# Moving ScalarE's and GpSimd's side work between the sixteen slots of a fused LoRA and sign-weight kernel

## The edit

ScalarE copies quarter q - 1 of m, in slots 4, 8 and 12, ahead of the slot's copy of the output scale, and waits there for `os` and not for `pre`. TensorE's own wait at t = 1 is dropped, since the copy of the output scale in slot t = 0, for which `os` of slot t = 1 waits, now comes behind the copy of m. The high parts of g move from slots 2, 4, 6 and 8 to slots 9, 10, 13 and 15. GpSimd does the bias of quarters 1 and 2 ahead of the low parts, and the last two low parts and the last bias behind `take_weights`.

```diff
-        GSLOT = {1: 0, 3: 1, 5: 2, 7: 3}
+        GSLOT = {8: 0, 9: 1, 12: 2, 14: 3}
...
                 next_bias(0)
+                next_bias(1)
+                next_bias(2)
                 next_low(0)
                 next_g(2)
                 next_low(1)
                 next_g(3)
-                next_bias(1)
-                next_low(2)
-                next_bias(2)
-                next_low(3)
                 if ahead2:
                     pool.wait_ge(oscale_ok, k.at(UN, 2))
                     take_weights(a, k.par)
+                next_low(2)
+                next_low(3)
                 next_bias(3)
...
+                    if ahead and q >= 1 and t == 0:
+                        with act.If(new == 1):
+                            act.wait_ge(os_done, k.at(UN, s + 1))
+                            evac_m(1 - k.par, q - 1)
                     act.wait_ge(os_done, k.at(UN, s + 1))
...
-                    if ahead:
-                        if q >= 1 and t == 0 or s == UN - 1:
-                            with act.If(new == 1):
-                                act.wait_ge(pre_done, k.at(UN, s + 1))
-                                for qq in ([q - 1] if t == 0 else [Q - 1]):
-                                    evac_m(1 - k.par, qq)
+                    if ahead and s == UN - 1:
+                        with act.If(new == 1):
+                            act.wait_ge(pre_done, k.at(UN, s + 1))
+                            evac_m(1 - k.par, Q - 1)
...
                             if s == 1:
                                 pe.wait_ge(glow_ok, k.at(Q, 2 * Q))
-                            if t == 1:
-                                pe.wait_ge(oscale_ok, k.at(UN, s + 2))
                             with pe.If(new == 1):
                                 product_m(q, M_CHUNKS[t], 1 - k.par)
```

## What the kernel has to compute

```python
Bx = einsum('bni,bri->bnr', x, B[ids])            # rank 16
y = einsum('bnr,bor->bno', Bx, A[ids])
routing = softmax(y @ gate_w.T, axis=1)           # 8 experts per row
in_scale = routing @ in_channel_scale
out_scale = routing @ out_channel_scale
out = x + (y * in_scale @ sign(weight).T) * out_scale + bias
```

## Where the time went without the edit

| | |
|---|---|
| time, median of 3 | 431.79 us |
| the profiled execution | 431.59 us, span 429.8 us |
| TensorE matmul busy | 387.1 us (90%) |
| VectorE busy | 216.1 us (50%) |
| ScalarE busy | 211.6 us (49%) |
| GpSimd busy | 244.4 us (57%) |
| share of TensorE in the chain that ended last | 69% (ScalarE 7%, VectorE 6%, DMA 6%, issue 8%) |
| matmuls of m (line 853) | 448 + 64, that is four times 128 |
| TensorE clock granted, mean | 0.987 |

### Profiler output for the unedited kernel

How to read it: one execution, slowest core, us unless ns; L and a number is a source line. 1 busy time by engine, 2 the same in 40 slices (tenths; PEclk the granted TensorE clock), 3 DMA queues, 4 the chain that set the end, 5 groups by cost and what they waited for, 6 DMA issues and landing times.

```text
span 429.8 us, 7072 instructions
## 1 busy us (share of the span) xinstructions
PE 387.1 (90%) x2110; PEld 205.1 (48%) x2111; DVE 216.1 (50%) x428; ACT 211.6 (49%) x355; POOL 244.4 (57%) x238
## 2 busy tenths in 40 slices
PE   0769999998999999899899999899899999898794
PEld 0656656654444544454444454444454545453331
DVE  5763443245843244355833245256823254356885
ACT  1657866466544334375634343466543423454442
POOL 3351209999973973339963983259954763184021
PEclk9969999999999999999999999999999999999998
DMA  7999993705763524345764343546673253452356
GB/s 256 415 409 409 414 377 122 288 2 197 259 209 136 181 110 183 141 154 218 270 201 164 123 167 126 195 149 224 217 244 142 98 196 115 179 196 99 149 199 239
DMA packets 40943, 87.80 MB, mean 204 GB/s; under 512 B 4698, under 2 KB 5850, under 8 KB 38618
## 3 DMA queue, kind: packets, MB, share of 16 engines
q1 hardware_dynamic: 40922, 87.53, 55.8%
HBM read 53.67 MB, written 33.55 MB: 203 GB/s over the span
## 4 chain that ended last, share of the span: by engine, by line
PE 69%; issue 8%; ACT 7%; DVE 6%; DMA 6%; SPq 1%; ACTq 1%; DVEq 0%
PE ps_m L853 22%; PE ps_pre L1004 17%; PE ps_x_T L830 10%; PE ps_p_T L839 8%; DMA x_rows<-in_L_ffn_weight_dram 6%; ACT scaled L589 4%; PE ps_oscale L1002 4%; PE ps_pre L853 3%; DVE x_rows L796 2%; DVE ps_pre L805 2%; ACT x_T L511 2%; PE ps_p_T L847 1%; PE ps_pre L873 1%; PE ps_oscale L873 1%; ACT scaled L537 1%
## 5 line engine op out<-in xcount | busy, mean ns | idle before, releaser
L438 POOL TENSOR_TENSOR x_rows<-x_rows,bias_rows 128x512 f32<-128x512 f32 x128 | 158.5, 1272 | 48.9 <-PE ps_x_T L830 37.3
L805 DVE TENSOR_TENSOR ps_pre<-ps_pre,scaled 128x512 f32<-128x512 f32 x124 | 86.6, 698 | 169.2 <-ACT scaled L589 116.8
L1004 PE MATMUL ps_pre<-m_rows,p_T 128*128 128x512 f32 x256 | 133.2, 601 | 7.2 <-DVE x_rows L796 6.8
L511 ACT ACTIVATE x_T<-ps_x_T 128x512 f32<-128x512 f32 x128 | 74.9, 597 | 125.4 <-PE ps_x_T L830 106.1
L853 PE MATMUL ps_m<-sign_w_T,g_parts 128*128 128x512 f16 x448 | 103.7, 379 | 3.3 <-ACT scaled L589 3.3
L589 ACT ACTIVATE scaled<-ps_oscale 128x512 f32<-128x512 f32 x128 | 76.2, 596 | 28.6 <-PE ps_oscale L1002 27.7
L830 PEld LDWEIGHTS ps_x_T<-ident,x_rows 128*128 128x128 f32 x512 | 61.2, 142 | 57.4 <-issue 50.1
L796 DVE TENSOR_TENSOR x_rows<-ps_pre,x_rows 128x512 f32<-128x512 f32 x124 | 83.9, 681 | 0.0
L830 PE MATMUL ps_x_T<-ident,x_rows 128*128 128x128 f32 x512 | 76.9, 278 | 0.6 <-issue 0.2
L853 PEld LDWEIGHTS ps_m<-sign_w_T,g_parts 128*128 128x128 f16 x448 | 42.4, 98 | 60.5 <-issue 17.4
L464 POOL TENSOR_TENSOR g_parts<-g_full,g_parts 128x512 f16<-128x512 f32 x24 | 27.8, 1159 | 64.8 <-ACT g_parts L505 64.8
(11 more groups left out here) (112 smaller groups left out, 183.7 us busy)
## 6 DMA issues: line engine op xcount, KB each, us to landing
x_rows<-in_x_dram SPq DMA_DIRECT2D x32, 1024.0 KB, 5.1
out_dram<-x_rows SPq DMA_DIRECT2D x31, 1024.0 KB, 4.2
x_rows<-in_L_ffn_weight_dram SPq DMA_DIRECT2D x16, 1024.0 KB, 10.9
a_cols<-in_L_cond_A_dram SPq DMA_DIRECT2D x1, 1024.0 KB, 6.0
m_rows<-in_L_cond_B_dram SPq DMA_DIRECT2D x1, 1024.0 KB, 8.3
bias_rows<-in_L_ffn_bias_dram SPq DMA_DIRECT2D x1, 1024.0 KB, 9.8
out_dram<-x_rows SPq DMA_DIRECT2D x4, 256.0 KB, 3.7
out_scale_stack<-p_T SPq DMA_DIRECT2D x9, 32.0 KB
```

What stands on the lines that cost most here:

```text
L438: nc.gpsimd.tensor_tensor(xs, xs, biasb[:, q * QW:(q + 1) * QW], ALU.add).then_inc(xbias_ok, 1)
L511: nc.scalar.activation(xT[:, u % XTB], psT[:, u % 2, :].rearrange("p (t n) -> p t n", t=T), ACT.Copy).then_inc(xT_ok, 1)
L805: V.tensor_tensor(to, pre, by, ALU.mult).then_inc(mul_done, 1)
L1004: mm(psPre[:, bank(k, s)], pT[:, k.par, t, :], m[:, sl], start=True, stop=True).then_inc(pre_done, 1)
```

## A guess before measuring

TensorE was taken to set the pace, with only its short waits for ScalarE to win: 431.8 - 2.1 (entries with m) - 2.6 (entries without) + 1.5 (high parts in late slots) = 428.6 us, range 426.4 to 431.6 us.

## On the chip

Change in run time: -1.2%.

The kernel takes 426.36 us (median of 4 runs, 425.89 to 427.51) against 431.73 us before on the same chip: a ratio of 0.988, 95% interval 0.9859 to 0.9901, or 5.4 us less. The profiled execution took 426.1 us, with a span of 424.3 us and a mean granted clock of 0.988.

A forecast was written before the change was run, and what follows sets the result against it.

The forecast's parts named there:

- Entries with an m: Slots 5, 9 and 13 of three entries: dropped wait gains 0.4, 0.1 and 0.2 us, 0.7 an entry, 2.1 in all.
- Slot 5 of the entries without an m: Wait before slot 6's product of x: 0.47 us; high parts leaving slots 4 and 6: about 0.2 us; 2.6 in all.
- The cost of the high parts in the late slots: High parts in slots 9, 10, 13, 15: 0.5 us lost per entry without m, 1.5 us in all.
- GpSimd: GpSimd's new order holds nobody up; its idle time before the low parts is long enough to take it.
- The way to 434.2 us: Late slots hide nothing: three high parts, 1.9 us, in each of three entries add 5.7 us; slower had chance 0.15.
- The 3.3 us of gain: Gain over the whole kernel assumed in the slower case, set against 5.7 us of added high parts.

## Looking back

### Why the prediction was right, and where its sum was not

The prediction was 428.6 us, with 426.4 to 431.6 us as its range. The direction and the place were right: the gain is idle time of TensorE at t = 1. The size was too small, 3.2 us forecast against 5.4 us measured, and 426.36 us lies on the very lower edge of the range, which it meets only when rounded. Two terms missed in the same direction: a gain of 1.5 us was not in the sum, and a cost of 1.5 us that was in it did not come. That the range still held the time is partly luck.

**The main cause** is where TensorE's wait for ScalarE's copy of the output scale stood: ahead of the condition on a new adapter, where it held every entry and kept TensorE from going on to the instructions behind the condition. With only this wait moved inside the condition, and nothing else changed, the time between the first and the last output-scale product fell by 3.97 of the 5.48 us. With the whole change but the wait put back, only 1.54 us of the gain was left. A wait put in the same place for a count already reached cost nothing (332.56 against 332.54 us), so it was the copy not being there yet that cost, not the wait as such.

**Entries with an m: right in sum.** Forecast were 0.4 us from slot 5, 0.1 from slot 9 and 0.2 from slot 13, so 0.7 us an entry and 2.1 us in all. Measured: 0.52 (slot 4 longer by 0.40, slot 5 shorter by 0.92), 0.09 and 0.10, and 0.05 in slot 1 that was not forecast; 0.76 us an entry and 2.29 us in all. Of the 0.76 us, 0.34 are the place of the wait; the other 0.42 come from freeing ScalarE ahead of its slot 5 copy. Either part does that: moving g alone gave 0.41 us, and the copy of m ahead with the wait dropped, without the moves of g, the full 0.76.

**Slot 5 of the entries without an m: the right wait, with a wrong helper.** Forecast were 0.47 us there, and 0.2 us because the high parts leave slots 4 and 6. The slot gave 0.42 to 0.55 us, and the same with the high part left in slot 4; slot 7 gave 0.03 us, and the product of slot 8 still waits 0.69 us where it waited 0.71. The high part in slot 4 was never in the way: ScalarE's copy of the output scale in slot 5 began 0.69 us after `os` with it (kernel before) and 0.70 us without (kernel after).

```profile
286.35 0.38 PE L1002 MATMUL ps_oscale<-out_scale_stack,r_T 72*128 72x512 bf16 x1
...
287.04 0.62 ACT L589 ACTIVATE scaled<-ps_oscale 128x512 f32<-128x512 f32 x1
...
283.02 0.38 PE L1003 MATMUL ps_oscale<-out_scale_stack,r_T 72*128 72x512 bf16 x1
...
283.72 0.59 ACT L594 ACTIVATE scaled<-ps_oscale 128x512 f32<-128x512 f32 x1
```

**Slot 1 of the entries without an m: missed.** The sum had nothing for it, and it gave 0.33 to 0.47 us in each of four entries, 1.5 us in all. The sign was in the trace, but not as a wait for ScalarE. These are slot 1 of entry 4 in the kernel before: ScalarE's copy, and the weight loads of the two sets of transposes around the wait.

```profile
278.63 0.59 ACT L589 ACTIVATE scaled<-ps_oscale 128x512 f32<-128x512 f32 x1
...
279.02 0.36 PEld L830 LDWEIGHTS ps_x_T<-ident,x_rows 128*128 128x128 f32 x3 [0.29 <-issue]
...
279.73 0.42 PEld L830 LDWEIGHTS ps_x_T<-ident,x_rows 128*128 128x128 f32 x4 [0.34 <-issue]
```

The copy ends at 279.22, before the first set of loads does, so it looks harmless. But the second set starts only at 279.73. The page calls the gap "issue", and the forecast priced only the gaps that named ScalarE.

**The cost of the high parts in the late slots: mis-sized.** Forecast were 0.5 us in each of three entries, 1.5 us in all. With the moves of g alone no slot got longer by more than 0.11 us, and its neighbour gained as much. ScalarE's copy in slot 11 did start later, 0.84 us after `os` in place of 0.63, but TensorE had 1.52 us of its own in that slot and took it 0.08 us after it was done. The 0.23 us that the entries without an m win in slot 9 they lose in slot 10, with the moves of g or without: there the softmax step on VectorE and its exponential on ScalarE come ahead of the copy.

**GpSimd: right.** Its new order held nobody up. The way to 434.2 us, high parts that add their full 0.64 us in the late slots, did not happen in any slot. The 3.3 us of gain that it counted on had no rows behind it; the same forecast summed its gains to 4.7 us.

**Not in the sum:** entry 0 gained 0.58 us where its likes gained 0.80 to 0.92, mainly because TensorE now reached slot 10 ahead of a load of x and stood there 0.93 us.

### What to carry to other kernels

A wait of its own ahead of a branch holds more than the work that it protects. Put it behind the condition that needs it, or on an instruction that does the work, and look for its cost in gaps called "issue" around the awaited event, too. Where equal pieces repeat, compare the lengths of the pieces between two marks: here most of them repeat to 0.01 us, and settle what medians with a spread of 1 us leave open. And an operation added to an engine costs nothing as long as it ends before its consumer arrives; price it at the consumer.

### What the runs showed of the hardware

The time from the awaited copy's end to TensorE's next start depends on what carries the wait. When the `os` matmul itself carries the wait, as it does in the program built from the kernel, TensorE is there at once; when the wait stands ahead of the condition, and so on the branch, it is not. Slot 9 to 10 of entry 4 shows both. In the kernel before, with a wait ahead of the condition as well:

```profile
297.20 0.60 ACT L589 ACTIVATE scaled<-ps_oscale 128x512 f32<-128x512 f32 x1 [0.57 <-PE ps_oscale L1002]
...
298.10 0.10 PEld L1002 LDWEIGHTS ps_oscale<-out_scale_stack,r_T 72*128 72x128 bf16 x1 [0.90 <-ACT scaled L589]
```

and after the change, with the wait on the product alone:

```profile
293.31 0.60 ACT L594 ACTIVATE scaled<-ps_oscale 128x512 f32<-128x512 f32 x1 [1.09 <-PE ps_oscale L1003]
...
293.95 0.10 PEld L1003 LDWEIGHTS ps_oscale<-out_scale_stack,r_T 72*128 72x128 bf16 x1 [0.65 <-ACT scaled L594]
```

The load follows the copy's end by 0.30 us before and by 0.04 us after. In slot 1 the same wait ahead of the condition left 0.51 us, in slot 5 0.39 us. The Trainium skill, Perfetto Trace Analysis, section "Per-engine timelines", has a matmul wait in a queue while the sequencer goes on to the next instruction, and an instruction that only the sequencer executes wait in the sequencer itself, which then fetches nothing. The trace agrees: 0.04 us against 0.30 to 0.51 us. How these divide between fetching, the branch and filling the queue no run here separates. In slot 1 the branch waits for the low parts of g as well, and the wait for the copy is an instruction of its own ahead of it; whether that is why slot 1 has more of it than slots 5 and 9 stays open.

The time before the first slot is a second spread. In five of the six profiled executions of the changed kernels the first `os` started between 84.51 and 84.78 us, in the sixth, with the wait put back, at 86.56. The kernel with a met wait in the same place started at 84.65 us, so the place of the wait is not the reason. In the late one the granted clock was 0.83 both from 20 to 30 and from 30 to 40 us, where the kernel before had 0.66 and 1.00, and TensorE got 50 matmuls through in the second of these stretches and not 87; what moved the dip stays open.
